# Two transformer layers on eight cores: layer 0 scores in row halves by turns, packed q and k in layer 1, and new engine orders

## The diff under test

- Layer 0's scores are taken by pairs of blocks (task P). The two blocks of a pair have their q and k in rows 0 to 63 and 64 to 127 of the same tiles, and their matmuls now alternate, each into its own bank; before, one block's six matmuls ran on one row half, and then the other's. There are three score banks in place of two; the separate bank of o is given up, o takes a side bank, and each part of o is added to x by VectorE by itself.
- The first part of q and k in unit 0 is a plain float32 product instead of a split one. h is split for both tiles at once.
- x comes first on its queue, laid out by rows; the context comes transposed, so that its two transposes go; the weights' order on the queues is new.
- In layer 1, q and k are projected as they are, 128 columns each. k gets its bias as ScalarE copies it out, q its bias and a mask of its head's 8 rows as VectorE copies it out to four tiles; v gets its bias at its eviction. The bias matmuls, the 512-column padded projections, their mask copies and the two vbias tasks are gone. Layer 1's four heads of a score pair alternate between two groups of 32 rows.
- Who copies T and who divides (N) is a list: VectorE divides 13 blocks of layer 0 (before: 2). The orders of all engines are new; there are 22 warm tasks (before: 31).

```diff
@@ -62,39 +46,39 @@
 ORDER = {
     "pe": """
-        warm00 warm00 warm00 warm00 warm00 warm00 warm00 warm00 ln00 ctx10 warm00 ln01 v12 q00 k00 q01 S00 k01 S01 q02 v00 S02
-        k02 S03 v01 T00 v02 q03 S04 k03 S05 k12 T01 T02 S06 v03 S07 T03 T04 k10 S10 PV00 T05 k11 S11 k13 PV01 S12 T06 S13 T07
-        PV02 o00 S14 S15 T10 PV03 o01 S16 T11 T12 o02 o03 T13 PV10 v13 PV11 T14 ln10 v10 S17 q20 q21 T15 T16 o10 o11 PV12 S20
-        T17 S21 o12 PV13 S22 S23 T20 o13 T21 v11 S24 S25 T22 PV20 ln11 S26 T23 S27 T24 q30 q31 PV21 T25 S30 S31 o20 PV22 S32 S33
-        T26 T27 o21 o22 T30 S34 S35 T31 PV23 S36 T32 S37 T33 PV30 T34 T35 o23 PV31 T36 T37 PV32 o30 o31 PV33 ln20 o32 vbias00
-        o33 gate00 up00 down00 ln21 warm00 gate01 up01 warm00 warm00 warm00 ln30 down01 k41 k40 q41 ln31 q40 k42 k43 S40 v41 v40
-        S41 k50 S42 T40 S43 T41 k51 S44 v50 S45 T42 PV40 T43 S46 R40 vbias01 S47 T44 T45 R41 PV41 R42 T46 T47 PV42 R43 o40 PV43
-        o41 o42 o43 warm00 warm00 warm00 warm00 ln40 q50 q51 S50 warm00 warm00 warm00 warm00 S51 S52 T50 S53 T51 R50 S54 T52
-        PV50 S55 T53 R51 S56 T54 o50 PV51 S57 T55 o51 T56 R52 warm00 warm00 T57 PV52 warm00 R53 PV53 o52 o53 warm00 warm00
-        warm00 warm00 warm00 ln50 up10 warm00 up11 warm00 down10
+        ln00 warm00 ln01 warm00 warm00 q00 k00 k01 P00 q01 v00 q03 P01 k02 q02 T00 v01 k03 T01 P02 v02 k11 T02 P03 T03
+        k12 PV00 P10 T04 T05 v03 k10 PV01 P11 v12 T06 T07 o00 PV02 P12 T10 o01 PV03 o02 T11 o03 v13 v10 T12 P13 ln10 T13
+        k13 q20 PV10 T14 T15 P20 o10 q21 PV11 P21 T16 v11 o11 T17 PV12 P22 PV13 T20 o12 o13 T21 P23 PV20 ln11 T22 T23
+        q30 q31 T24 T25 P30 o20 T26 PV21 P31 PV22 o21 T27 P32 T30 PV23 T31 o22 o23 T32 T33 PV30 P33 T34 ln20 PV31 T35
+        gate00 PV32 T36 T37 o30 o31 PV33 o32 o33 up00 down00 ln21 warm00 gate01 up01 down01 warm00 ln30 k40 ln31 warm00
+        q40 k41 P40 warm00 v41 v40 warm00 k50 P41 warm00 T40 T41 warm00 warm00 P42 T42 T43 PV40 R40 R41 P43 T44 T45 PV41
+        R42 o40 T46 T47 PV42 o41 R43 PV43 o42 o43 ln40 warm00 warm00 q50 warm00 warm00 P50 warm00 P51 v50 warm00 T50 T51
+        P52 T52 T53 warm00 R50 R51 PV50 P53 o50 T54 T55 PV51 R52 T56 T57 PV52 o51 R53 PV53 o52 o53 warm00 warm00 warm00
+        warm00 ln50 up10 up11 down10
...
+ACT_COPIES = frozenset((
+    1, 2, 3, 4, 8, 9, 12, 13, 14, 15, 16, 17, 18, 20, 21, 23, 25, 26, 35, 38, 39, 43, 46, 47,
+))
 def copier(g):
-    if g >= 4 * BLOCKS:
-        return "act" if g % 4 == 3 else "dve"
-    return "act" if g % 2 else "dve"
+    return "act" if g in ACT_COPIES else "dve"
+DVE_NORMS = frozenset((
+    3, 4, 6, 9, 10, 13, 16, 17, 18, 27, 28, 30, 31,
+))
 def normer(g):
-    return "dve" if g >= 4 * BLOCKS - 2 else "pool"
+    return "dve" if g in DVE_NORMS else "pool"
 def signals_of(task):
...
@@ -138,51 +130,58 @@
     if kind == "N":
         engine = normer(BLOCKS * u + i)
         return [("rd_ready", "dve", 1), ("normed_" + engine, engine, 1)]
+    if kind == "q" and u >= 4:
+        return [("side_ready", "pe", 1), ("q1_first", "dve", 1), ("q1_last", "dve", 1)]
+    if kind == "k" and u >= 4:
+        return [("side_ready", "pe", 1), ("k1_ready", "act", 1)]
     if kind in ("q", "k"):
-        return [("side_ready", "pe", 1)] + ([("qk_hi", "act", 1), ("qk_lo", "dve", 1)] if u < 4 else [("qk1_low", "act", 1), ("qk1_ready", "dve", 1)])
+        return [("side_ready", "pe", 1), ("qk_hi", "act", 1), ("qk_lo", "dve", 1)]
+    if kind == "P":
+        return [("scores_ready", "pe", 1)]
...
         hidden = sb("hidden", [P, 4, P])
         banks = [ctx.enter_context(nc.psum_tensor(f"bank{i}", [P, 512], F32)) for i in range(8)]
-        score_bank = banks[0:2]
-        t_bank = banks[2:4]
-        pv_bank = banks[4]
-        o_bank = banks[5]
+        score_bank = banks[0:3]
+        t_bank = banks[3:5]
+        pv_bank = banks[5]
         side_bank = banks[6:8]
...
@@ -398,19 +388,18 @@
         with nc.Block() as block:
             @block.sync
             def _(sp):
-                sp.dma_start(X[:, :, :], x_in.rearrange("(t p) d -> p t d", p=P)).then_inc(x_loaded, 16)
-                sp.dma_start(full(ident), ident_in).then_inc(consts_loaded, 16)
-                sp.dma_start(C[:, :, :], ctx_in.rearrange("(t p) d -> p t d", p=P)).then_inc(ctx_loaded, 16)
+                sp.dma_start(X[:, :, :], x_in).then_inc(x_loaded, 16)
+                for j in (0, 1, 3):
+                    sp.dma_start(wqk_f[:, j, :, :], wqk_sa[j, :, :, :]).then_inc(wqk_loaded[j], 16)
+                sp.dma_start(full(wv0[0]), wv0_sa).then_inc(w_loaded["wv0"], 16)
+                sp.dma_start(wk_ca_f, wk_ca).then_inc(wk_ca_loaded, 16)
                 sp.dma_start(full(wv0[1]), wv0_ca).then_inc(w_loaded["wv0c"], 16)
-                for j in range(1, 4):
-                    sp.dma_start(wqk_f[:, j, :, :], wqk_sa[:, j, :, :]).then_inc(wqk_loaded[j], 16)
-                sp.dma_start(full(wv0[0]), wv0_sa).then_inc(w_loaded["wv0"], 16)
+                sp.dma_start(full(wq_ca_s), wq_ca).then_inc(wq_ca_loaded, 16)
+                for k in ("wo0",):
+                    for dst, src in weights[k]:
+                        sp.dma_start(full(dst), src).then_inc(w_loaded[k], 16)
                 sp.dma_start(full(rows), rows_in).then_inc(rows_loaded, 16)
-                sp.dma_start(wk_ca_f, wk_ca).then_inc(wk_ca_loaded, 16)
-                sp.dma_start(full(wq_ca_s), wq_ca).then_inc(wq_ca_loaded, 16)
-                for n in range(4):
-                    sp.dma_start(qk_bias[SLOT * n:SLOT * n + 2, :], qk_bias_in[n, :, :]).then_inc(qk_bias_loaded, 16)
-                for k in ("wo0", "kv1c", "vb", "ff0", "qkv1", "ff1"):
+                for k in ("ff0", "qkv1", "qkv1c", "wo1", "ff1"):
                     for dst, src in weights[k]:
...
                         if u == 0:
-                            pe.wait_ge(consts_loaded, 32)
-                        nc.tensor.transpose(b[:, 0:P], z[:, i, :], ident[:, :]).then_inc(side_ready, 1)
-                    elif kind == "ctx":
-                        b = side(task)
-                        pe.wait_ge(ctx_loaded, 16)
-                        pe.wait_ge(consts_loaded, 32)
-                        for tt in range(TT):
-                            last = nc.tensor.transpose(b[0:DC, tt * P:(tt + 1) * P], C[:, tt, :], ident[:, :])
-                        last.then_inc(side_ready, 1)
+                            pe.wait_ge(consts_loaded, 16)
+                        nc.tensor.transpose(b[:, 0:P], z[:, i, :], ident).then_inc(side_ready, 1)
                     elif kind in ("q", "k") and u < 2:
                         b = side(task)
                         which = "qk".index(kind)
-                        if u == 0:
+                        if u == 0 and i == 0:
+                            pe.wait_ge(wqk_loaded[0], 16)
+                            for tt in range(TT):
+                                pe.wait_ge(h32_ready, nth(h32_ready, "ln", 0, tt))
+                        elif u == 0:
                             pe.wait_ge(w_lo_ready(i), nth(w_lo_ready(i), "wsplit", 0, i))
-                            for tt in range(TT):
-                                pe.wait_ge(h_lo_ready, nth(h_lo_ready, "ln", 0, tt))
+                            pe.wait_ge(h_lo_ready, nth(h_lo_ready, "hl", 0, 0))
                         else:
                             pe.wait_ge(ca_lo_ready, nth(ca_lo_ready, "wsplit", 1, i // 2))
                             pe.wait_ge(c_lo_ready, nth(c_lo_ready, "ctx", 1, 0))
                         a_h, a_l = (c_hi, c_lo) if u == 1 else (h_hi, h_lo)
                         for j in range(2):
-                            if u == 0:
-                                w_h, w_l = (w[:, i, which, j * P:(j + 1) * P] for w in (wqk_hi, wqk_lo))
+                            o = b[:, j * S:(j + 1) * S]
+                            if u == 0 and i == 0:
+                                last = mm(o, wqk_f[:, 0, which, j * P:(j + 1) * P], hs[0][:, :], start=True, stop=True)
...
-                        b = side(task) if is_side(task) else bank_of(task)
-                        n, tt, which = 3 + UNITS[u][1], i // 2, "qk".index(kind)
-                        cs, w = slots_of(task)
-                        row = SLOT * (2 * UNITS[u][1] + which)
-                        if kind == "q":
-                            pe.wait_ge(q_scaled, nth(q_scaled, "scale", 1, u - 4))
-                            if (u, i) == (4, LAST_GATE[2]):
-                                pe.wait_ge(gelu, nth(gelu, *LAST_GATE))
-                            g = BLOCKS * u - 2 + i
-                            pe.wait_ge(t_copied(g), nth(t_copied(g), *block_task("T", g)))
-                        pe.wait_ge(qk_bias_loaded, 64)
-                        half = cs[0] // 2
-                        mm(b[:, 0:2 * w], qk_bias[row:row + 2, half * P:(half + 1) * P], qk_bias[row:row + 2, 2 * P + S - w:2 * P + S + w],
-                           start=True, stop=False, tile_position=(row, 0))
```

(173 more changed lines are left out.)

285 lines of the change are left out of this document (131 added, 154 removed).

## What the kernel has to compute

```python
def _attention(xq, xkv, wq, wk, wv, wo, bo):      # layer 0, D_HEAD = 64
    q = (xq @ wq).reshape(B, S, N_HEADS, D_HEAD)
    k = (xkv @ wk).reshape(B, T, N_HEADS, D_HEAD)
    v = (xkv @ wv).reshape(B, T, N_HEADS, D_HEAD)
    attn = softmax(einsum('bihd,bjhd->bhij', q, k) * D_HEAD ** -0.5)
    return einsum('bhij,bjhd->bihd', attn, v).reshape(B, S, D_ATTN) @ wo + bo
# layer 0
h = _layernorm(x, ln1_g, ln1_b)
x = _attention(h, h, sa_wq, sa_wk, sa_wv, sa_wo, sa_bo) + x
h = _layernorm(x, ln2_g, ln2_b)
x = _attention(h, cond_emb, ca_wq, ca_wk, ca_wv, ca_wo, ca_bo) + x
h = _layernorm(x, ln3_g, ln3_b)
p = h @ ff_w1 + ff_b1
a, gate = (p[..., :D_FF], p[..., D_FF:])
x = a * gelu(gate) @ ff_w2 + ff_b2 + x
# layer 1: _mha has q = q_in @ wq.T + bq, and so on, and heads of width 8
x = x + _mha(h1(x), h1(x), sa...)
x = x + _mha(h2(x), context, ca...)
x = x + gelu(h3(x) @ mlp_w1.T + mlp_b1) @ mlp_w2.T + mlp_b2
```

## Baseline

| | |
|---|---|
| time, median of 3 runs | 193.99 us (193.73 to 194.17) |
| span of the profiled execution, slowest core, first to last instruction | 189.9 us (cores: 184.7 to 189.9) |
| busy: TensorE, its weight loads | 175.0 us (92%), 136.3 us (72%) |
| busy: VectorE, ScalarE, GpSimd | 95.6, 96.0, 51.0 us |
| chain that ended last | TensorE 83%, issue 5%, DMA 4%, VectorE 4% |
| instructions | 3551 |

### Profiler output for the unedited kernel

One profiled execution on the slowest core, in us unless ns is written; L12 is line 12 of the kernel. 1 busy time (PEld: TensorE's weight loads), 2 busy tenths in 40 slices (PEclk: granted clock), 3 DMA queues, 4 the chain that ended last, 5 costly groups with the idle time before them and its releaser, 6 DMA issues.

```text
span 189.9 us, 3551 instructions; the slowest of 8 cores (184.7 to 189.9 us)
## 1 busy us (share of the span) xinstructions
PE 175.0 (92%) x1230; PEld 136.3 (72%) x1230; DVE 95.6 (50%) x235; ACT 96.0 (51%) x296; POOL 51.0 (27%) x70
## 2 busy tenths in 40 slices
PE   7078999999999999999999899999999979899964
PEld 7047778788877987888888876644677848568854
DVE  0183666667544359655654565417155333746330
ACT  2127676777537558677764351454344213645511
POOL 2034594453415245455612211020000020000020
PEclk9999999999999999999999999955555795555887
DMA  5899998000000000000000000000000000000000
GB/s 81 190 315 242 315 373 277 4 5 0 0 3 0 0 3 2 0 5 0 0 3 0 3 2 0 0 3 0 0 0 2 3 0 0 0 0 3 0 0 14
DMA packets 4016, 8.79 MB, mean 46 GB/s; under 512 B 824, under 2 KB 1560, under 8 KB 3872
## 3 DMA queue, kind: packets, MB, share of 16 engines
q1 hardware_dynamic: 3600, 7.91, 14.3%
q10 hardware_dynamic: 288, 0.28, 1.1%
q0 software_dynamic: 112, 0.39, 0.9%
HBM read 8.51 MB, written 0.07 MB: 45 GB/s over the span
## 4 chain that ended last, share of the span: by engine, by line
PE 83%; issue 5%; DMA 4%; DVE 4%; POOL 1%; ACT 1%; DVEq 0%; ACTq 0%; POOLq 0%
PE bank L631 15%; PE bank L483 9%; PE bank L656 9%; PE bank L485 5%; PE bank L616 5%; PE bank L683 5%; PE bank L484 5%; PE bank L565 5%; PE bank L576 5%; PE bank L554 4%; DMA x_res<-in_x 4%; PE bank L496 3%; PE bank L661 2%; PE bank L720 2%; PE bank L536 2%
## 5 line engine op out<-in xcount | busy, mean ns | idle before, releaser
L772 ACT ACTIVATE probs<-bank,neg_max 128x256 f32<-128x256 f32 x96 | 44.5, 472 | 20.5 <-DVE neg_max L871 16.8
L871 DVE TENSOR_REDUCE neg_max<-bank 128x2 f32<-128x512 f32 x48 | 32.7, 687 | 25.6 <-PE bank L616 14.7
L458 POOL TENSOR_TENSOR probs<-probs,rd 128x512 f32<-128x512 f32 x30 | 31.0, 1041 | 33.5 <-DVE rd L875 33.4
L631 PE MATMUL bank<-ident,probs 128*128 128x128 f32 x192 | 35.9, 328 | 0.0
L631 PEld LDWEIGHTS bank<-ident,probs 128*128 128x128 f32 x192 | 25.8, 166 | 5.9 <-issue 3.6
L890 DVE COPY probsT<-bank 128x512 f32<-128x512 f32 x28 | 19.3, 688 | 9.2 <-PE bank L631 9.2
L483 PE MATMUL bank<-k_hi,q_hi 64*128 64x256 f32 x64 | 19.7, 330 | 0.4 <-DVE k_lo L857 0.4
L772 ACT ACTIVATION_READ_ACCUMULATOR probs<-bank,neg_max 128x1 f32 x96 | 19.3, 201 | 0.0
L656 PE MATMUL bank<-probsT,v 128*64 128x128 f32 x256 | 17.5, 279 | 0.0
L784 ACT ACTIVATE probsT<-bank 128x512 f32<-128x512 f32 x20 | 12.0, 600 | 10.7 <-PE bank L631 10.7
L484 PE MATMUL bank<-k_lo,q_hi 64*128 64x256 f32 x64 | 16.6, 278 | 0.0
(11 more groups left out here) (108 smaller groups left out, 261.9 us busy)
## 6 DMA issues: line engine op xcount, KB each, us to landing
wo_s<-in_wo SPq DMA_DIRECT2D x1, 1024.0 KB, 13.2
probsT<-in_wqk_sa SPq DMA_DIRECT2D x3, 256.0 KB, 8.3
wv_sa_s<-in_wv_sa SPq DMA_DIRECT2D x1, 512.0 KB, 8.1
wq_ca_s<-in_wq_ca SPq DMA_DIRECT2D x1, 512.0 KB, 12.4
wo_s<-in_wo SPq DMA_DIRECT2D x1, 512.0 KB, 13.2
vcols<-in_vcols SPq DMA_DIRECT2D x1, 512.0 KB, 14.4
w_0s<-in_w SPq DMA_DIRECT2D x1, 512.0 KB, 14.4
wqk_sa_s<-in_wqk_sa SPq DMA_DIRECT2D x1, 512.0 KB, 15.3
```

What stands on the lines that cost most here:

```text
L458: nc.gpsimd.tensor_tensor(probs[:, g % 4, :, :], probs[:, g % 4, :, :], rd[:, g % 4, :].unsqueeze(2).to_broadcast([P, 2, S]), ALU.mult).th ...
L631: last = nc.tensor.transpose(t_bank[g % 2][:, kb * 256 + j * P:kb * 256 + (j + 1) * P], probs[:, g % 4, j, kb * P:(kb + 1) * P], ident[:, :])
L772: last = fn(probs[:, g % 4, j, :], score_bank[g % 2][:, j * S:(j + 1) * S], ACT.Exp, bias=neg_max[:, g % 4, j:j + 1], accum_out=den[:, g % ...
L871: nc.vector.tensor_reduce(neg_max[:, g % 4, :], scores, AX.X, ALU.max, negate=True).then_inc(max_done, 1)
```

## Forecast, written ahead of the run

The prediction took TensorE to set the pace in layer 0's attention and to make up most of layer 1's chain. Terms: 194.0 - 10 (layer 0) - 13 (layer 1) - 1 (start) = 170 us, range 160 to 182.

## Measured

The edit saved 15.8% of the run time.

The changed kernel took 163.81 us (median of 6 runs, 161.98 to 175.01) against 193.79 us in the same call; the ratio is 0.8424, 95% interval 0.834 to 0.8507.

What follows compares the result with a forecast made beforehand.

Steps and rivals of the forecast that it cites:

- Layer 0's scores, forecast 10 us: Layer 0 attention: row halves side by side cut a block from 0.90 to about 0.5 us, 12.8 us over 32; 10 left.
- ScalarE and VectorE then stand near 80% and take some back: Layer 0 attention: with shorter scores, ScalarE and VectorE near 80% reduce the 12.8 us gain to an estimated 10 us.
- Layer 1, forecast 13 us after a discount from 21: Layer 1's chain from 100 us on: bias, vbias, projection and score savings total 21.3 us, of which 13 us is kept.
- the bias products: Layer 1, TensorE: the bias matmuls, 8.3 us of the chain, go entirely.
- the projections: Layer 1, TensorE: the projections, 9.6 us of the chain, fall to about a third, a gain of 6.4 us.
- The products for the bias of v (vbias, forecast 2.6): Layer 1, TensorE: the vbias products, 2.6 us of the chain, go entirely.
- the scores: Layer 1, TensorE: of 10.0 us of scores, 4 go if row groups overlap.
- The discount of 8 us: Layer 1: 21.3 us cut to 13, as VectorE's 4.5 and ScalarE's 5.6 us of work in 10 us then show.
- The start, forecast 1 us: Kernel start: dropping the context's transposes and no longer splitting the first product gives 1 us.
- The clock, named as the way to end slower: Layer 0: TensorE, no longer full, loses its clock; up to 40 us cost, about 210 us in all; slower had chance 0.05.

## Review

### Why the time fell to 163.8 us, where 170 was forecast

The forecast was 170 us in 160 to 182, as a sum of three terms: 10 us from layer 0's scores, 13 from layer 1, 1 from the start. The direction and the main mechanism held. Layer 0's term hit; layer 1's came near by two misses that cancel; the start's was too small by 4.8 us, most of what the forecast is off by. The main cause of the measured gain of 30 us is work taken from TensorE, which was busy for 175.0 us and is now for 141.2: layer 0's score matmuls run two at a time on the two row halves of the array (26.2 us of score matmuls became 14.6), and layer 1's padded projections and bias products are gone (17.9 us became 2.9). With the halves of each pair kept apart, at no other change, the kernel took 180.3 in place of 163.8 us, and with products like the old ones of layer 1 put back 183.5 us.

**Layer 0's scores, forecast 10 us: right, with a flaw in the count.** Layer 0 behind the first score fell from 96.0 to 86.1 us, 9.9 us. The reasoning was that column halves ran side by side in the product with v (64 ns against 136 ns an instruction), so row halves would. They do: by turns, two matmuls start together every 0.12 us, where one did. The Trainium skill, TensorEngine Tiling (Array Packing), Key Properties, says that tiles operate independently and can load weights and multiply in parallel; by that rule the trace agrees. What the forecast missed is that the kernel before overlapped already in five of the six places where two score blocks were neighbours in its order (1.25 us for two in four of them). Scores cost it 26.2 us, not 32 x 0.90 = 28.8, and 14.6 us after, which is 11.6 us of matmul time and not 12.8. The gain of running side by side lies more in putting the two blocks next to each other than in the turns: with the turns alone undone a pair took 1.25 in place of 0.93 us and the kernel 167.2 us, 3.2 us more; kept fully apart, the pair took 2.12 us and the kernel 16.5 us more, of which some 5 us is the product put between the halves. The new engine orders add close to nothing in layer 0: kept apart and less that product it takes an estimated 99 us, where the kernel before without its overlaps takes 98.6.

**"ScalarE and VectorE then stand near 80% and take some back": right in the load, small in effect.** In 60 to 80 us VectorE went from 11.9 to 14.6 and ScalarE from 13.0 to 15.9 us, while TensorE went from 20.0 to 19.4 of 20. Of 19.0 us that keeping the halves apart put on TensorE, 16.5 came out in the time; of the 5.1 us that undoing the turns put on it, 3.2. So it is still the limit there for the larger part.

**Layer 1, forecast 13 us after a discount from 21: 11.9 us in the trace, but partly by luck.** The terms for the work that went were sized well. From the starts of the matmuls, the bias products took 8.4 us (forecast 8.3), and the projections fell from 9.5 to 2.9 us, 6.6 us (forecast 6.4). The products for the bias of v (vbias, forecast 2.6) were 2.7 us in all, of which 0.9 us stood in layer 0. The step that failed is the scores: 4 us were to be gained there by turns, and they rose from 10.6 to 14.3 us instead. The old layout kept the high and low parts in three copies within each slot of 32 rows and so needed one instruction for a matmul; the packed q and k are plain float32 and need two, which the forecast did not price. A pair of blocks went from 1.44 to 2.0 us at the half clock. That row groups run side by side was right: with q and k rounded to the one-pass type, at lower precision, a pair took 0.73 us, all scores 5.1 us, and the kernel 154.5 us, 9.3 us faster. The discount of 8 us was given for waits on VectorE and ScalarE. TensorE's time without work in layer 1 did rise, from 6.4 to 10.2 us, so 3.8 us of it was that; the scores' miss of 7.7 us more than made up for the rest, which is luck. Putting products like the old ones back cost 19.6 us, more than the 15 us that the kernel before paid for them, because nearly all of them then ran at half the clock: from layer 0's end to the end of layer 1's self-attention (unit 4) the kernel took 44.3 us with them, 27.8 without, and 38.4 before the change.

**The start, forecast 1 us: mis-sized, it gave 5.8.** The first score starts at 12.43 in place of 18.27 us. The forecast counted TensorE's transposes and the unsplit product, and read over the 7.9 us for which x, the kernel's input, was on its way, at the head of the chain of the kernel before; x is now there after 2.5 us, and VectorE starts on it 5.3 us sooner (3.32 in place of 8.65). From there to the first score it is 9.1 us, where it was 9.6, so what the forecast did count gave 0.5 us. Why x comes sooner is open. The layout in memory is worth 0.4 us of it: with the old one x came at 3.71 us and the kernel took 163.9 us. With 256 KB of weights first on ScalarE's queue, ahead of the constants, x came at 4.77 us and the first score at 15.27 us, but by a wait for the constants that the kernel before did not have. Nor is x equally late on all its cores: VectorE starts on it at 5.5 to 8.8 us before the change, and at 3.2 to 3.9 us after. Neither change alone brought back 8.6 us.

**The clock, named as the way to end slower: it did not happen.** Through layer 0 the granted clock is at its full level in both, though TensorE now has small gaps. In layer 1 the clock falls to half in both: before, about 8 us behind the end of layer 0, now about 3 us behind it, after waits of TensorE for the layer norm of which one is 1.3 us. Over all of layer 1 the mean granted clock is 0.66 before and 0.71 now. So the clock neither caused nor undid the gain, but it doubles the price of a product in those stretches: a bias product of 512 columns took 1.0 us at the full clock and 2.0 us at half.

### What to carry to other kernels

Two blocks of products on different row halves of TensorE, each into its own bank, cost what one does if their matmuls alternate (0.93 us here, for 0.90), and 1.25 us in place of 1.8 if the blocks are only neighbours in the order. Look in the old trace for places that overlap already before counting the gain. Work on TensorE in a stretch at half the clock counts double, so an experiment that puts work back must be compared with where the old kernel had it. A layout that saves projections but turns one-pass products into two-pass ones should be priced with both numbers. Read the head of the chain as well: the first load is a term of its own.

### What the runs showed of the hardware beyond expectation

- As the trace records the starts, TensorE starts a matmul on the free row half ahead of earlier ones on the other half. With six on one half and then six on the other, the seventh started 0.34 us after the first, at 46.59 us, with the third, while the fourth to sixth of its predecessors were still to start (the twelve start in nine steps of about 0.12 us, and the next task at 47.50 us). The trace does not name the row half; that it is the seventh is read from its 0.38 us, which only the first of a block has, and from the nine steps. The Trainium skill, TensorE: Matmul & The Clock Gate, The mechanism, has matmuls in strict program order in start and end, with only weight loads pulled ahead; the starts measured here say otherwise, and the measurement decides.
- A product over all rows with one column, put between the two halves, ended that overlap altogether: it took 0.31 us itself, and a pair 2.12 us in place of 1.25. Less the 0.31 us that is 1.81 us, twice a block alone.
- Products on different groups of 32 rows run side by side too: four one-pass score products by turns took 0.73 us at the half clock, where two on one group took 0.72 us.
- A load of 128 KB took 7.9 us at the start of the kernel before and 2.5, 2.9 and 4.0 us in three kernels that differ in its layout and in what stands on the other queue. That is on the slowest core of each; over the eight cores of the kernel before, VectorE could start on it at 5.5 to 8.8 us.
